# First projections between the transposes of the norm, and the second batch's norm inside the first batch's last down projection

### What does this kernel compute?

```python
xn = layernorm(x)                                    # x: 16 x 2048 x 1024, float32
q, k, v = (split_heads(xn @ W + b) for W, b in ...)  # 16 heads of 64
att = softmax(causal(q @ k.T / 8))
s = layernorm(att @ v @ Wo + bo) * gamma + beta
h = silu(xn @ w_gate.T) * (xn @ w_up.T)              # int weights / 127, hidden 3072
g = silu(h @ w_down.T)
out = x + s * g
```

### What does the change do?

The first projections of a batch are no longer a block behind the norm. Their groups are put in the order of the tokens they need (key, query and two value groups for each 512 tokens), and a new event "T" in the list of events stands for one step of the norm. In the first batch, six steps come before the first group and one behind each of the first twelve groups. In the second batch, the steps run inside the last down projection of the first batch: TensorE does the transposes of one tile before every second chunk `c` from 8 to 20 of each half (14 tiles), and the last two tiles come at the head of the second batch. The tiles of `x` for it are loaded by GpSimd's queue, into buffers that lie elsewhere than before, and the norm uses the four PSUM banks that the running half leaves free. The weights `k` and `q` of the next pair come at the end of the first projections; before, they came in their middle.

```diff
-    xt = [f32(128 + 4 * i, 1024) for i in range(3)]
-    xnt = [f32(140 + 4 * i, 1024) for i in range(2)]
+    xt = [f32(178 + 4 * i, 1024) for i in range(3)]
+    xnt = [f32(80 + 4 * i, 1024) for i in range(2)]
...
+    def first_fill(b):
+
+        groups = []
+        for j in range(4):
+            groups += [("k", 0, j), ("q", 0, j), ("v", 0, 2 * j), ("v", 0, 2 * j + 1)]
+        pos = {g: i for i, g in enumerate([g for g in groups if g[0] != "v"])}
+        if b:
+            seq = [("T", 16), ("T", 17), ("W", "k", 0, 0), ("W", "q", 0, 0)]
+        else:
+            seq = [("T", 0), ("T", 1), ("W", "k", 0, 0), ("T", 2), ("W", "q", 0, 0)] + [("T", i) for i in range(3, 6)]
+        for gi, g in enumerate(groups):
+            if gi == 2:
+                seq += [("W", "v", 0, 0), ("W", "v", 0, 1)]
+            total = 48 if g[0] == "v" else 24
+            seq.append(("F", g, 0, total // 2, False))
+            before = groups[gi - 1] if gi else ("v",)
+            if before[0] != "v":
+                seq.append(("N", 0, before[2] + (4 if before[0] == "q" else 0), pos[before]))
+            if gi == 15:
+                seq.append(("X", 0))
+            seq.append(("F", g, total // 2, total, True))
+            if gi < 12 and not b:
+                seq.append(("T", 6 + gi))
+        return seq + [("W", "k", 1, 0), ("W", "q", 1, 0)]
...
+    def norm_bank(b, m):
+
+        if b == 0:
+            return pb[m % 6]
+        return pb[4 + m % 4] if m < 14 else pb[m % 4]
...
+                def rows(lo, hi):
+
+                    for t in range(lo, hi):
+                        n = 16 + t
+                        e.wait_ge(v_xn, n - 2)
+                        e.dma_start(out=xt[n % 3], in_=A(x_in, n * 128 * D,
+                                                         [[D, 128], [1, D]])).then_inc(ld_x[1][n % 3], 16)
+
                 for tt in range(16):
                     n = b * 16 + tt
+                    if b == 0 and tt == 12:
+                        e.wait_ge(t_m6, 96)
+                        rows(0, 11)
+                    if b == 0 and tt == 14:
+                        rows(11, 16)
...
+                    elif ev[0] == "T":
+                        for tt in ((14, 15) if ev[1] == 16 and b else () if b else (ev[1] - 1,)):
+                            if 0 <= tt < 16:
+                                transposes(b, tt)
...
+                            if idx == 0:
+                                e.wait_ge(v_lo, b * 32 + 2 * (2 * i + 2 if kind == "v" else 4 * i + 4))
+                                e.wait_ge(a_g, 32 * b)
...
                         for c in range(NHC):
+                            if k == 3 and half == 0 and c in (8, 10, 12, 14, 16, 18, 20):
+                                if c == 8:
+                                    e.wait_ge(v_c, 96)
+                                transposes(1, (c - 8) // 2)
+                            if k == 3 and half == 1 and c in (8, 10, 12, 14, 16, 18, 20):
+                                if c == 8:
+                                    e.wait_ge(a_g, 28)
+                                transposes(1, 7 + (c - 8) // 2)
...
                     for t4 in range(4):
                         n = k * 4 + t4
+                        if k == 3 and t4 == 0:
+                            for i in range(9):
+                                norm_step(1, i)
+                        if k == 3 and t4 == 2:
+                            for i in range(9, 16):
+                                norm_step(1, i)
```

More of the change, by code:

```diff
@@ L157, in build_program @@
     v_const = sem("v_const")
-    ld_x = [sem("ld_x%d" % i) for i in range(3)]
+    ld_x = [[sem("ld_x%d_%d" % (b, i)) for i in range(3)] for b in range(NB)]
     v_bn = sem("v_bn")
@@ L254, in diag, with fill @@
         return a >= 4 * qb
-    def fill(pair, b, first):
+    def fill(pair):
         seq = []
         k = pair - 1
[L260 to L264, removed]
+        vset = k // 2 + 1
+        if k % 2 == 0 and k < 6:
             seq += [(0, ("W", "v", vset, 0)), (0, ("W", "v", vset, 1))]
         groups = [("k", pair, i) for i in range(4)] + [("q", pair, i) for i in range(4)]
-        if first:
-            groups += [("v", 0, i) for i in range(8)]
-        elif k < 6:
+        if k < 6:
             groups += [("v", vset, 4 * (k % 2) + i) for i in range(4)]
-        n = 0
         for gi, g in enumerate(groups):
@@ L277, in fill @@
                 if m == total // 2 and 1 <= gi <= 8:
-                    seq.append((0, ("N", pair, gi - 1)))
+                    seq.append((0, ("N", pair, gi - 1, gi - 1)))
                 if m == total // 2 and gi == 9:
@@ L286, in fill @@
         if len(groups) == 8:
-            seq += [(1e-3, ("N", pair, 7)), (1e-3, ("X", pair))]
+            seq += [(1e-3, ("N", pair, 7, 7)), (1e-3, ("X", pair))]
         return seq
+    def first_fill(b):
[21 more added lines that the diff above has]
+        return seq + [("W", "k", 1, 0), ("W", "q", 1, 0)]
     def joined(events):
@@ L313, in flush @@
             late.clear()
-        for e in joined([e for _, e in fill(0, b, True)]):
+        for e in first_fill(b):
             if e[0] in "NX":
@@ L323, in attention_order @@
         for k in range(NHG):
-            seq = fill(k + 1, b, False) if k + 1 < NHG else []
+            seq = fill(k + 1) if k + 1 < NHG else []
             if b == 0 and k < 7:
@@ L422, in _, with weights @@
             for b in range(NB):
+                nload = 0
+                def weights():
+                    if iw >= 2:
+                        e.wait_ge(v_w, iw - 1)
+                    e.dma_start(out=WST[iw % 2], in_=w_source(WITEMS[b][nload])).then_inc(ld_w[iw % 2], 16)
                 if b:
                     e.wait_ge(t_dl, b * 32)
[L425 to L434, removed]
+                    for i in range(2):
+                        weights()
                         iw += 1
                         nload += 1
+                else:
+                    for tt in range(16):
+                        if tt >= 3:
+                            e.wait_ge(v_xn, tt - 2)
+                        e.dma_start(out=xt[tt % 3], in_=A(x_in, tt * 128 * D,
+                                                          [[D, 128], [1, D]])).then_inc(ld_x[0][tt % 3], 16)
+                        if tt in (2, 3, 7, 8):
+                            weights()
+                            iw += 1
+                            nload += 1
                 q = b * 32
@@ L443, in _ @@
                     if ev[0] == "W" and nload < NW[b] and nload <= ahead:
-                        e.wait_ge(v_w, iw - 1)
-                        e.dma_start(out=WST[iw % 2], in_=w_source(WITEMS[b][nload])).then_inc(ld_w[iw % 2], 16)
+                        weights()
                         iw += 1
@@ L593, in _, with transposes @@
             for b in range(NB):
-                for tt in range(16):
-                    n = b * 16 + tt
+                def transposes(c, tt):
+                    n = c * 16 + tt
                     e.wait_ge(v_xn, n + 1)
@@ L598, in _ @@
                         m = tt * 2 + g
[L599 to L602, removed]
+                        ring = 4 if c else 6
+                        if m >= ring:
+                            e.wait_ge(v_lo, c * 32 + m - ring + 1)
                         for j in range(4):
                             dc = g * 4 + j
-                            ins = e.transpose(pb[m % 6][:, j * 128:(j + 1) * 128],
+                            ins = e.transpose(norm_bank(c, m)[:, j * 128:(j + 1) * 128],
                                               xnt[n % 2][:, dc * 128:(dc + 1) * 128], idf_s[:, :])
                         ins.then_inc(t_tr, 1)
-                e.wait_ge(v_lo, (b + 1) * 32)
                 for ev in ORDER[b]:
@@ L771, in _ @@
                             e.wait_ge(v_c, 24 * (k + 1))
+                            if k == 3:
+                                e.wait_ge(v_lo, 32 + 14)
                         for c in range(NHC):
+                            if k == 3 and half == 0 and c in (8, 10, 12, 14, 16, 18, 20):
[6 more added lines that the diff above has]
+                                transposes(1, 7 + (c - 8) // 2)
                             w = k * 24 + half * 12 + c // 2
@@ L805, in _, with norm_step @@
             for b in range(NB):
-                for i in range(18):
+                def norm_step(c, i):
                     if i < 16:
-                        n = b * 16 + i
+                        n = c * 16 + i
                         e.wait_ge(v_mv, n + 1)
@@ L818, in _ @@
                             m = tt * 2 + g
-                            e.wait_ge(t_tr, b * 32 + m + 1)
+                            e.wait_ge(t_tr, c * 32 + m + 1)
                             e.activation(xn4[:, 0, g * 4:g * 4 + 4, tt * 128:(tt + 1) * 128],
-                                         pb[m % 6][:, 0:512].rearrange("p (dc j) -> p dc j", dc=4),
```

(23 more changed lines are left out.)

### Where does the old version spend its time?

One profiled execution on the slowest core, in us unless ns is written; L12 is line 12 of the kernel. 1 busy time (PEld: TensorE's weight loads), 2 busy tenths in 40 slices (PEclk: granted clock), 3 DMA queues, 4 the chain that ended last, 5 costly groups with the idle time before them and its releaser, 6 DMA issues.

```text
span 4617.4 us, 88319 instructions; the slowest of 8 cores (4603.3 to 4617.4 us)
## 1 busy us (share of the span) xinstructions
PE 4359.0 (94%) x32160; PEld 2632.9 (57%) x32160; DVE 2619.6 (57%) x4548; ACT 1590.3 (34%) x2916; POOL 74.3 (2%) x143
## 2 busy tenths in 40 slices
PE   5999999999899999999959999999998999999998
PEld 3545444544348585858535554444543485858584
DVE  5365565666576465656264555555565674646462
ACT  3344444445203131313133444444452031313130
POOL 0000000000000000000000000000000000000000
PEclk7999999999999999999969999999999999999999
DMA  3124242321234555454430000000013345454544
GB/s 110 32 74 84 75 84 68 84 67 47 67 115 167 190 163 194 163 194 164 169 114 24 13 26 17 19 22 15 11 47 79 120 168 188 171 189 170 189 169 149
DMA packets 186886, 486.13 MB, mean 105 GB/s; under 512 B 80288, under 2 KB 96928, under 8 KB 185760
## 3 DMA queue, kind: packets, MB, share of 16 engines
q1 hardware_dynamic: 166640, 406.02, 26.7%
q0 software_dynamic: 19824, 74.46, 6.1%
HBM read 422.75 MB, written 82.84 MB: 109 GB/s over the span
## 4 chain that ended last, share of the span: by engine, by line
PE 85%; DVE 5%; issue 4%; ACT 4%; DMA 3%; DVEq 0%; SPq 0%; ACTq 0%; POOL 0%; POOLq 0%
PE banks L756 25%; PE banks L634 13%; PE banks L783 13%; PE banks L699 12%; PE banks L671 8%; PE banks L720 7%; PE banks L629 7%; ACT mem L864 2%; DMA mem<-scr_wd 1%; DVE tiny L974 1%; DVE mem L1054 1%; PE banks L645 1%; DVE mem L1059 1%; DMA mem<-x 0%; DVE mem L992 0%
## 5 line engine op out<-in xcount | busy, mean ns | idle before, releaser
L756 PE MATMUL banks<-mem 128*128 128x256 bf16 x10752 | 1175.4, 273 | 5.0 <-ACT mem L929 2.7
L756 PEld LDWEIGHTS banks<-mem 128*128 128x128 bf16 x10752 | 1051.8, 98 | 129.3 <-issue 6.4
L864 ACT ACTIVATE mem<-banks,tiny 128x512 f32<-128x512 f32 (+3 forms) x1280 | 693.2, 625 | 865.5 <-PE banks L671 858.7
L1059 DVE TENSOR_TENSOR mem<-mem 128x512 bf16<-128x512 f32 (+3 forms) x1280 | 744.3, 608 | 383.3 <-ACT mem L864 318.1
L634 PE MATMUL banks<-mem 128*128 128x512 bf16 x3072 | 719.3, 382 | 24.3 <-DVE tiny L1027 13.7
L783 PE MATMUL banks<-mem 128*128 128x512 bf16 x3072 | 667.0, 380 | 5.5 <-DMA mem<-scr_wd 5.5
L634 PEld LDWEIGHTS banks<-mem 128*128 128x128 bf16 x3072 | 288.4, 98 | 411.1 <-issue 98.8
L699 PE MATMUL banks<-mem 128*64 128x512 bf16 (+3 forms) x3840 | 482.9, 358 | 35.2 <-DVE mem L1059 18.4
L783 PEld LDWEIGHTS banks<-mem 128*128 128x128 bf16 x3072 | 300.5, 98 | 369.0 <-issue 11.0
L671 PE MATMUL banks<-mem 64*128 64x512 bf16 (+3 forms) x3840 | 415.9, 348 | 13.0 <-ACT mem L864 12.4
L629 PE MATMUL banks<-mem 128*128 128x256 bf16 x3072 | 354.2, 273 | 21.4 <-DVE tiny L1027 21.4
(11 more groups left out here) (75 smaller groups left out, 2931.8 us busy)
## 6 DMA issues: line engine op xcount, KB each, us to landing
mem<-scr_gu SPq DMA_DIRECT2D x192, 896.0 KB, 5.1
mem<-scr_wd SPq DMA_DIRECT2D x192, 512.0 KB, 5.1
mem<-x SPq DMA_DIRECT2D x64, 512.0 KB, 6.1
scr_gu<-mem POOLq DMA_DIRECT2D x24, 896.0 KB, 3.9
mem<-wqk SPq DMA_DIRECT2D x32, 512.0 KB, 3.9
scr_o<-mem SPq DMA_DIRECT2D x128, 128.0 KB, 1.8
mem<-scr_o SPq DMA_DIRECT2D x64, 256.0 KB, 3.7
scr_s<-mem POOLq DMA_DIRECT2D x32, 512.0 KB, 2.9
```

The costliest lines, as they stand in the source:

```text
L756: ins = e.matmul(bank, wgu[u % 3][:, wf * 512 + dc * 128:wf * 512 + dc * 128 + 128], rows, start=(part == 0 and dc == 0), stop=(part == 1 ...
L864: e.activation(PT[J % 2][t][:, 0:N], pb[t][:, 0:N], AF.Exp, bias=NEGM[k % 2][:, hh:hh + 1], scale=0.125).then_inc(a_ex, 1)
L1059: e.tensor_sub(PL[J % 2][t][:, 0:N], PT[J % 2][t][:, 0:N], PH[J % 2][t][:, 0:N]).then_inc(v_pp, 1)
```

### How fast was the old version?

| | |
|---|---|
| times of three runs, us | 4619.79, 4798.59, 5255.83 |
| profiled execution, us | 4618.98 |
| its span on the slowest core, us | 4617.4 |
| TensorE matmul busy | 4359.0 us, 94% |
| VectorE busy | 2619.6 us, 57% |
| ScalarE busy | 1590.3 us, 34% |
| down projection's matmuls (L783) | 667.0 us for 3072 |
| first batch, 40 to 60 us: TensorE busy, granted clock | 8.46 of 20 us, 0.50 |
| first batch, 120 to 140 us | 18.28 of 20 us, 1.00 |
| second batch's norm, 2340 to 2360 us | 8.89 of 20 us, 0.50 |

### Faster or slower?

The edit saved 1.0% of the run time.

The changed kernel takes 0.9897 of the time of before, with a 95% interval of 0.9873 to 0.9921: faster by 1%.

A forecast was written before the change was run, and what follows sets the result against it. Where the change acts, TensorE was taken to wait for the norm, paced by VectorE at 4.20 us a tile. The terms 21 + 42 - 16 = 47 us, off 4619.79, gave 4572 us, range 4548 to 4602.

The forecast's parts named there:

- The base: Whole kernel: the predicted saving was counted down from 4619.79 us, the lowest time of before.
- First batch: Start to first score: projections from near 46 us, taking 109; scores at 155 instead of 176.6, minus 21 us.
- Second batch: Last down matmul to first score: 108 us instead of 170, minus 62; down projection pays 20; net minus 42.
- Given back: First scores of both batches: converting the next pair's key and query weights later costs 16 us in all.
- The way to the other side: Both sets of projections: clock stays at half, each costs 91 us more, about 4730 us; slower by over 2%, chance 0.04.

### Why the sum of the prediction came out, and which of its steps failed

The main cause of the outcome is the second batch's norm. With that norm put back behind the down projection, and the first batch interleaved as changed, the kernel took 1.0011 of the time of before (0.9998 to 1.0023) against 0.9897 for the whole change. With the first batch's norm put back alone it took 0.9933. The stage times say the same: between the last down matmul and the next projection 77.5 us became 14.6, for 12.6 us more of down projection.

- The base; this is the step that failed. The prediction counted 47 us down from 4619.79 us, the lowest of three times of before, to 4572, with a range of 4548 to 4602, though the other two times were 4798.59 and 5255.83. The changed kernel took 4572.09, 4575.81, 4764.74 and 4925.42 us. Their median, 4670.27, lies outside the range, just as the median of before over four runs was 4710.05 and not 4619.79. The lowest time was taken for the typical one, and the range had no room for the long times that were already on the table. The change itself has the predicted size: lowest against lowest it is 47.7 us, and the ratio of 0.9897 is what 47 us would be. But that agreement is in part luck, as the terms below show.
- First batch, predicted 21 us earlier at the first score; measured 9 (174.1 to 165.2, added up from the stage medians of the cores). This term was mis-sized. The projections did start early, at 38.0 us and not 46, but took 127.2 us instead of the 109 expected. Of those 109, 83 were the groups and 12 the transposes, so that the small norm products and "some waits" had 14. The products took 3.3 us, but TensorE waited 21.5 us on the slowest core, and the granted clock between 60 and 120 us was 0.84 to 0.96, which made the matmuls longer. The cause is the order in ScalarE's list: drain of a group, then its part of the norm step, so that VectorE, held by the norm's copy, came late to the group's subtraction. With ScalarE's part of the norm step ahead of the drain and nothing else changed, the 12.6 us of waits for the group's subtraction were gone, the granted clock from 60 to 120 us was 1.00 on the core compared, the same stretch took 107.9 us, and the median span fell by 19.7 us (one execution). So the first batch had the predicted gain in it, and more: its first score came at 145.9 us. The Trainium skill, in "Perfetto Trace Analysis", under "Tensor Engine Instruction (MATMUL, LD_WEIGHTS)", calls ScalarE and VectorE strict in their order. The trace agrees: ScalarE had drained a group at 86.40 us, but VectorE, which stood idle until 87.47 for the copy of the norm's tile, began the group's subtraction only at 88.67, behind the norm's.
- Second batch, predicted 62 us less from the last down matmul to the first score, and measured 58.8 (168.4 to 109.6): nearly right. The down projection was to pay 15 us for transposes and 5 for waits and paid 12.6 in all: 14 tiles at 0.87 us are 12.2, and on the slowest core no wait stood between them. VectorE's norm step fits into 4.32 us (3.45 of matmuls and 0.87 of transposes), and the loads of `x` through GpSimd's queue came in time, even though the DMA engines were busy 0.74 of the time over the whole down projection. This term was 7 us too dear.
- Given back, predicted 16 us at the first scores, for the next pair's weights that are converted behind the last projection; measured about 3 in the first batch (71.3 to 74.1 up to the tenth step, again from the medians) and 4.0 in the second. Too large by 9. With the conversions moved ahead of the last value groups, the scores won 1 to 3 us and the projections lost over 4, and the median span was 6.5 us longer. So the late conversion is not simply a cost: a conversion takes 2.3 us on ScalarE and VectorE, and TensorE waited 3.7 us where two of them stood between a group's drain and its subtraction. Such a wait is also a part of why the second batch's projections take 95.0 us instead of 90.9: on one core TensorE waits 5.3 us for the value weights, which are converted only after the first query group.
- The way to the other side, the clock at half through both sets of projections for a time of about 4730 us (its own terms, 4619.79 and twice 91 less 63, add up to 4739), did not happen, but a part of it did in the first batch. After a wait of 3.04 us, 24 matmuls took 7.02 us, where 24 take 5.18 at full clock. The Trainium skill, in "TensorE: Matmul & The Clock Gate", under "HAM oscillation — how this bites in real kernels", says that a wait between bursts of matmuls can make the next burst start at the low clock. The trace agrees.

The sum came out because the misses cancelled: 12 us too much for the first batch, 4 too little for the second (3 too much in the gap, 7 too dear below it), 9 too much given back. About 3 us more are lost in the rest of the span; 2.7 of them appear in the second batch's first gate and up projection (148.3 to 151.0 us), also in every experiment. What causes that is open; no run was made for it.

One cost appears in no single term. In median spans, putting the first norm back cost 9.1 us and the second 48.7 (4613.8 against 4565.1), together 57.8, but the whole change gained only 45.2. By an estimate from these three numbers, which assumes that the two parts add up, some 12 us go to what both of those kernels kept, the new order of groups and weights. The stages agree: with the first norm put back, the first projections still took 94.1 us against 91.0 before, and with the second put back, the second batch still took 94.4 and 72.8 us (projections, and scores up to the tenth step) against 90.9 and 69.6. No run changed the order alone.

### What carries over to other kernels?

When work is interleaved, count for each engine not only its busy time but what stands between one stage's end and the drain that frees the next: put the background work of a drain engine ahead of the drain, where it overlaps with the matmuls, not behind it. A change of two places in a list (107.9 instead of 127.2 us) was worth more here than interleaving the first batch at all (9.1 us). And hide latency-bound work under the stage with the idlest helpers: under the down projection the norm cost only its transposes at once, while under the projections it had to share the drains, and came near that cost only in the better order (107.9 us, against 94.1 for the same projections behind the norm).

### What did the runs show of the hardware that was not expected?

Set between matmuls without a wait, the transposes at the full clock are cheaper than I took them for: 8 of them held TensorE for 0.87 us inside the down projection, where I had reckoned with 1 us. Behind a gap, at a granted clock of 0.50, 8 took 1.96 us. After a wait of 3.04 us, and after another of 2.95 us, 24 matmuls took 7.02 and 7.03 us instead of 5.18, and the granted clock in the 20 us stretches around them was 0.84 to 0.96; with these waits gone it was 1.00 from 60 to 120 us on the same core, at a busy share of TensorE of 0.92 to 0.96.
